# Decoder block on one core: x of later batches loaded in 32x32 blocks instead of turned by TensorE, and the last x1 norms moved into the first FFN batch

## The chip, the cores and the metric

The kernel runs on one core of a Trainium2 chip. The metric is device time in microseconds (us) of one execution. The engines are TensorE (PE; its weight loads are PEld), VectorE (DVE), ScalarE (ACT), GpSimd (POOL) and SyncE (SP), which here only issues DMAs. Each takes its own instructions in order and waits for the others by semaphores.

## The reference

x is (4, 512, 512), ctx is (4, 512, 256), all float32. Three sublayers, each with a residual and a layer norm behind it:

```python
# 1 linear attention with decay, 16 heads of 32, chunks of 128
q, k, v = silu(x @ Wq), silu(x @ Wk), silu(x @ Wv)
o = lightning_attn(q, k, v, log_decay)             # per chunk: masked scores, and a carried state
o = group_rms_norm(o * sigmoid(x @ Wg1 @ Wg2)) * norm_w
x1 = layer_norm(x + o @ Wo)
# 2 attention over ctx: energy = (ctx Wq^T + bq)(ctx Wk^T + bk)^T, softmax of its negative, times x1
x2 = layer_norm(x1 + attention @ x1)
# 3 FFN with fp8-rounded weights
y = (silu(x2 @ gate * gate_scale) * (x2 @ up * up_scale)) @ down * down_scale
out = layer_norm(x2 + y)
```

## The kernel before

**Staging.** Phase 1 does sublayer 1 for the four batches: `first_batch_start`, then a hardware loop over i = 0 to 2 whose body is `heads(i, i+1) + outputs_and_values(i, i+1)`, then `last_batch` for batch 3. Phase 2 does sublayers 2 and 3. Its attention for batch 0 is woven into `last_batch` (the stages named "X"), and this stretch, from the last heads to the first FFN tile, is the passage. Then for each batch `pipeline` runs the FFN in 16 steps f (12 of gate and up products, L881, and 4 of down products, L895), with the attention of the next batch between them (`X_STAGES`). Every engine walks the same list of stages in the same order and does its own part of each, so the lists are the order of each queue.

**Precision.** A float32 operand is split in a high part (a copy by ScalarE to `..._hi`) and a low part (source minus high, by VectorE, `..._lo`), and a product is three matmuls. Wherever a tile is turned, the result passes ScalarE and then VectorE before PE can use it.

**The x of a batch.** SP loads x of batch b+1 into `xy` at stage ("scores", b, 1) (L1135). At ("x", b+1, t), between the values of head group g=2, PE turns tile t by four transposes into a PSUM bank (L1423), ScalarE copies it to `xt_hi` (L1337), VectorE writes `xt_lo` (L1627, one operand in PSUM), and SP loads the same x rows again as residual (L1138). q of the next batch (L1442), in the list right behind scores of g=3, needs all of it.

**A head group g** has these stages: scores (PE L1478), probs (VectorE, mask by `decay`, four instructions, L1641), q and k of the next group (PE L1442, silu by ScalarE L1353), state (PE L1498 from `kn`; VectorE L1651, L1654), values (PE L1402, L1407, four chunks; chunk 1 needs VectorE's state), gate (PE L1505, ScalarE L1374), gated (VectorE: product L1667 and block transpose L1671; ScalarE: square `osq`, L1359), k_turned (PE L1488; ScalarE writes `kn`, L1368, behind `osq`), norm_factors (VectorE sum L1676; POOL power L1280 and scaling of `ogt`, L1282), turned_back (VectorE L1683) and ot of the group before (ScalarE L1380, VectorE L1687, both operands in SBUF). prep rounds a piece of the FFN weights: VectorE L1618 and L1621, POOL L1257 and L1263. POOL also multiplies q by its decay (L1274).

**The end of a batch.** out (PE L1540; L1518 and L1524 in the last batch; VectorE adds the residual, L1694), stats (VectorE L1699 to L1701, POOL L1288 and L1291) and norm (VectorE L1605), for four tiles; SP stores x1 (L1169).

**The passage.** xm is attention times x1 (PE L796), the residual and its statistics (VectorE L1032 to L1037), rstd (POOL L634 and L637) and the norm (L956), which yields `x2n`; x2t turns x2n (PE L811), with a high and a low part. squares are 24 squared pieces of the FFN weights (20 by ScalarE L708, 4 by POOL L650), which PE sums into column norms (L789) for the scales. The first FFN tile waits for x2t of all four tiles.

Of the kernel before, what the change touches and what calls it, by code (L numbers as in the profile page):

```python
# [74 lines left out]
def build(nc, x, ctx_in, ld, wq, wk, wv, wo, wg1, wg2, nw, xwq, xbq, xwk, xbk,
# [15 lines left out]
    with ExitStack() as top:  # L91
# [21 lines left out]
        with ExitStack() as ph:  # L113
# [140 lines left out]
            def heads(b, nb):  # L254

                st = []
                for g in range(G):
# [25 lines left out]
                    st += [("gated", b, g), ("k_turned",) + later, ("norm_factors", b, g), ("prep", b, (1, 3, 4, 6)[g])]  # L283
# [18 lines left out]
            def last_batch():  # L302
# [17 lines left out]
                    ("turned_back", b, g), ("ot_hi", b, g), ("ot_lo", b, g), ("prep", b, 6),  # L320
                    ("out", b, 0), ("X", "squares", 0), ("X", "xm_x2", 0), ("stats", b, 0), ("prep", b, 7), ("prep", b, 8),
                    ("out", b, 1), ("stats", b, 1), ("norm", b, 0), ("X", "squares", 1), ("X", "xm", 1),
                    ("X", "squares", 2), ("X", "xm", 2), ("X", "squares", 3), ("X", "xm", 3),
                    ("out", b, 2), ("stats", b, 2), ("norm", b, 1), ("X", "x2t", 0, 1), ("X", "norms"), ("X", "x2t", 2, 3),
                    ("out", b, 3), ("X", "scales"), ("stats", b, 3), ("norm", b, 2), ("norm", b, 3)]

            def run(eng, stage, x_stage, inner_tile, down_tile, tail=None):
# [11 lines left out]
                if tail is None:  # L339
                    pipeline(eng, x_stage, inner_tile, down_tile)  # L340
                else:
                    pipeline_with_tails(x_stage, inner_tile, down_tile, tail)

            def run_loads(sp, stage, first_loads, later_loads, second_ctx, second_x1, loop):
# [5 lines left out]
                for st in last_batch():  # L350
# [6 lines left out]
                    elif st == ("X", "x2t", 2, 3):  # L357
# [3 lines left out]
                loop()  # L361


        with ExitStack() as ph:
# [33 lines left out]
            y3 = s2("y3", [P, C, D])  # L398
            down_b = s2("down_b", [P, D])
# [1331 lines left out]
```

## Time and profile before

| | |
|---|---|
| three timed runs | 633.28, 633.70, 634.39 us; median 633.7 |
| profiled execution | 634.36 us, of which the span from the first to the last instruction is 632.3 us |
| mean granted TensorE clock | 0.989 of full |
| PE busy | 611.9 us (97%), 4401 matmuls |
| PEld, DVE, ACT, POOL busy | 386.7, 436.3, 221.2, 330.6 us |
| chain that ended last | PE 87%, DVE 4%, ACT 3%, POOL 3%, DMA 1% |

The stages as they lie in the span: start to 31.3 us, the three loop batches to 99.4, 167.5 and 235.6, the last batch of phase 1 with the passage to 319.8, and the FFN of batches 0 to 3 to 402.5, 483.3, 564.2 and the end. Matmul durations in a timeline overlap (each is pipelined with the next), so the distance between starts is what one costs. In a timeline several equal instructions in a row are one row with their count.

### The profile page before, as it was taken

What the parts mean: (1) busy time and instruction counts of PE and PEld (TensorE: products, weight loads), DVE (VectorE), ACT (ScalarE), POOL (GpSimd) and SP (SyncE); (2) the same over time, 40 slices, a digit from 0 to 9 for tenths busy, and PEclk for the clock granted to TensorE, in tenths of its full rate; (3) what the DMA queues carried; (4) which work ended last, traced back from release to release, by engine and by line L of the source; (5) the groups of instructions that cost most, each with busy time, mean ns of one, the idle gap of its engine ahead of it and who ended that gap; (6) DMA issues with size and microseconds to landing.
All of it is one profiled execution on the core that took longest, in us unless ns stands there. A gap on an engine that the chain in (4) does not pass through costs nothing.

```text
span 632.3 us, 11887 instructions
## 1 busy us (share of the span) xinstructions
PE 611.9 (97%) x4401; PEld 386.7 (61%) x4401; DVE 436.3 (69%) x776; ACT 221.2 (35%) x438; POOL 330.6 (52%) x337
## 2 busy tenths in 40 slices
PE   5999999999999999999799999999999999999996
PEld 4776787768867787667655464455654555544444
DVE  4868866886778777887987855678456775565434
ACT  6344331343034312467425611157201472113310
POOL 4179675869576965847743232442324521346333
PEclk9999999999999999999799999999999999999999
DMA  6703312321215114342082145420453000520001
GB/s 204 196 19 102 101 35 100 116 83 45 104 27 168 37 65 120 101 114 56 24 187 40 19 67 101 133 50 14 67 102 122 28 0 1 100 66 34 0 1 66
DMA packets 96927, 47.63 MB, mean 75 GB/s; under 512 B 71808, under 2 KB 80768, under 8 KB 96896
## 3 DMA queue, kind: packets, MB, share of 16 engines
q1 hardware_dynamic: 95696, 46.69, 27.9%
q10 hardware_dynamic: 1200, 0.53, 0.3%
q8 instruction: 18, 0.29, 0.2%
q14 instruction: 13, 0.11, 0.1%
HBM read 35.68 MB, written 11.53 MB: 75 GB/s over the span
## 4 chain that ended last, share of the span: by engine, by line
PE 87%; DVE 4%; ACT 3%; POOL 3%; DMA 1%; issue 1%; SPq 0%; POOLq 0%; DVEq 0%; ACTq 0%
PE bank L881 25%; PE bank L1442 13%; PE bank L895 13%; PE bank L796 8%; PE bank L1453 7%; PE bank L1540 6%; PE bank L1402 3%; PE bank L1478 2%; PE bank L1407 2%; PE bank L811 1%; PE bank L1462 1%; DMA xy<-in_x_dram 1%; PE bank L1423 1%; PE bank L1488 1%; PE bank L1505 1%
## 5 line engine op out<-in xcount | busy, mean ns | idle before, releaser
L881 PE MATMUL bank<-x2t_hi,wgu 128*128 128x512 f16 x384 | 145.7, 379 | 0.0
L881 PE MATMUL bank<-x2t_lo,wgu 128*128 128x512 f16 x384 | 145.5, 379 | 0.0
L665 POOL TENSOR_TENSOR fu_lo<-fu,fu_hi 128x512 f16<-128x512 f32 x48 | 56.1, 1169 | 122.1 <-ACT fu_hi L756 122.0
L895 PE MATMUL bank<-wdn,fu_hi 128*128 128x512 bf16 (+1 forms) x204 | 73.5, 367 | 0.0
L895 PE MATMUL bank<-wdn,fu_lo 128*128 128x512 bf16 (+1 forms) x204 | 73.5, 366 | 0.0
L1280 POOL TENSOR_TENSOR rs<-ss_e,neg_half 128x16 f32<-128x16 f32 x16 | 48.5, 3034 | 40.5 <-DVE ss_e L1678 40.5
L762 ACT ACTIVATE th<-bank,tanh_scale 128x512 f32<-128x512 f32 x48 | 32.9, 686 | 103.1 <-PE bank L881 103.0
L881 PEld LDWEIGHTS bank<-x2t_hi,wgu 128*128 128x128 f16 x384 | 37.5, 98 | 47.1 <-issue 3.8
L881 PEld LDWEIGHTS bank<-x2t_lo,wgu 128*128 128x128 f16 x384 | 37.6, 98 | 42.8
L1257 POOL TENSOR_TENSOR raw<-raw,magic 128x512 f32<-128x512 f32 x36 | 50.8, 1411 | 12.6 <-DVE magic L1621 12.6
L1065 DVE SCALAR_TENSOR_TENSOR tu<-th,bank 128x512 f32<-128x512 f32 x48 | 32.7, 681 | 22.6 <-ACT th L762 22.6
L1070 DVE SCALAR_TENSOR_TENSOR fu<-bank,fuse_scale,tu 128x512 f32<-128x512 f32 x48 | 36.0, 751 | 11.1 <-PE bank L881 9.1
L1641 DVE TENSOR_TENSOR probs<-bank,decay 128x512 f32<-128x512 f32 x64 | 39.6, 681 | 4.0 <-PE bank L1478 4.0
L634 POOL TENSOR_TENSOR ve<-mv,eps_tile 128x1 f32<-128x1 f32 x32 | 9.6, 300 | 49.8 <-DVE mv L1087 36.2
L895 PEld LDWEIGHTS bank<-wdn,fu_hi 128*128 128x128 f16 x204 | 19.9, 98 | 22.1 <-issue 0.8
L1263 POOL TENSOR_TENSOR wgu<-raw,magic 128x512 f32 (+1 forms) x24 | 31.2, 1300 | 3.8 <-POOL raw L1257 3.3
L895 PEld LDWEIGHTS bank<-wdn,fu_lo 128*128 128x128 f16 x204 | 20.0, 98 | 21.3
L756 ACT ACTIVATE fu_hi<-fu 128x512 f16<-128x512 f32 x48 | 29.9, 623 | 5.5 <-DVE fu L1070 5.5
L1687 DVE TENSOR_TENSOR ot_lo<-og,ot_hi 128x512 fp32r<-128x512 f32 x16 | 21.2, 1325 | 11.7 <-ACT ot_hi L1380 11.7
L673 POOL TENSOR_TENSOR y<-y,x2k 128x512 f32<-128x512 f32 x15 | 19.0, 1268 | 17.1 <-DVE y L1108 17.1
L1442 PE MATMUL bank<-xt_hi,wq_hi 128*128 128x512 f32 x64 | 26.4, 413 | 1.2 <-DVE xt_lo L1627 1.2
L796 PE MATMUL bank<-att_hi,x1t_hi 128*128 128x512 f32 x64 | 27.0, 422 | 0.3 <-DVE att_lo L942 0.3
(214 smaller groups left out, 1399.6 us busy)
## 6 DMA issues: line engine op xcount, KB each, us to landing
xy<-in_x_dram SPq DMA_DIRECT2D x32, 256.0 KB, 4.2
x_scratch<-xy SPq DMA_DIRECT2D x16, 256.0 KB, 2.8
x1n<-x_scratch SPq DMA_DIRECT2D x16, 256.0 KB, 3.9
out_dram<-y SPq DMA_DIRECT2D x16, 256.0 KB, 2.0
raw<-in_L_ffn_gate_w_dram SPq DMA_DIRECT2D x12, 256.0 KB, 2.7
raw<-in_L_ffn_up_w_dram SPq DMA_DIRECT2D x12, 256.0 KB, 2.9
raw<-in_L_ffn_down_w_dram SPq DMA_DIRECT2D x12, 256.0 KB, 2.6
x1b<-x_scratch SPq DMA_DIRECT2D x48, 64.0 KB, 2.5
```

Of the source, the lines that this page charges most:

```text
L665: nc.gpsimd.tensor_tensor(fu_lo[:, f, :], fu[:, f % 2, :], fu_hi[:, f, :], ALU.subtract).then_inc(flo_done, 1)
L762: nc.scalar.activation(th[:, f % 2, :], bank[f % 2][:], ACT.Tanh, scale=tanh_scale[:, f:f + 1]).then_inc(th_done, 1)
L796: mm = nc.tensor.matmul(out_, a(k), bb(k), start=(k == 0 and q == 0), stop=(k == len(ks) - 1 and q == 2))
L881: mm = nc.tensor.matmul(bank[first_bank + f % 2][:], wgu[:, w, k, f * P:(f + 1) * P], xt[:, k, :], start=(k + q == 0), stop=(k == K - 1 an ...
L895: mm = nc.tensor.matmul(bank[4 + t % 2 + h][:, cols], fa[:, f, t * P:(t + 1) * P], wdn[:, f, cols], start=(f + q == 0), stop=(f == FT - 1 ...
L1070: nc.vector.scalar_tensor_tensor(out=fu[:, f % 2, :], in0=bank[2 + f % 2][:], scalar=fuse_scale[:, f:f + 1], in1=tu[:, f % 2, :], op0=ALU. ...
L1257: nc.gpsimd.tensor_tensor(piece, piece, magic[:, r % 2, :], ALU.add).then_inc(raw_added, 1)
L1280: nc.gpsimd.tensor_tensor(rs[:, g, :], ss_e[:, g, :], neg_half[:], ALU.pow).then_inc(rs_ready, 1)
L1442: mm = nc.tensor.matmul(bank[n % 2][:], wt["w" + name][:, k, g * P:(g + 1) * P], xt[:, k, :], start=(k + i == 0), stop=(k == K - 1 and i = ...
L1453: mm = nc.tensor.matmul(bank[n % 2][:], xt[:, k, t * P:(t + 1) * P], wt["wv"][:, k, :], start=(k + i == 0), stop=(k == K - 1 and i == 2))
L1540: mm = nc.tensor.matmul(bank[6 + c % 2][:], ot[:, k, c * P:(c + 1) * P], wt["wo"][:, k, :], start=(k + i == 0), stop=(k == K - 1 and i == 2))
L1641: nc.vector.tensor_tensor(probs[:, :, j, :], bank[SC_BANK[j]][:].rearrange("p (c s) -> p c s", c=C), decay[:, g, j, :].unsqueeze(1).to_bro ...
```

## The change

Two things.

**x in blocks.** SP loads x of batch b+1 not as rows but in sixteen pieces, `x_blocks[b, k, q]`, each of 32 partitions and rows of 32 values (128 bytes), so that every 32x32 block lies where its transpose will be. Pieces with k = 0 and 1 are issued at ("scores", b, 0), k = 2 and 3 at ("scores", b, 1). VectorE then turns the blocks of one k in place in one instruction, at the new stages ("x_turn", nb, k): k = 0 behind turned_back of g=1, k = 1 behind gated of g=1, k = 2 ahead of turned_back of g=2, k = 3 behind it. PE does nothing for x any more. ScalarE copies `xyb[:, t]` to `xt_hi` when PE has done k of g=3, VectorE subtracts with both operands in SBUF, and PE waits for them in q of group 0, one k at a time. The residual load waits for xt_lo instead of PE.

**The last x1 norms.** stats and norm of the last batch leave `last_batch` and run in FFN tiles f = 9 to 14 of batch 0 (`LAST_X1`); SP stores their x1 tiles between the x2 stores of that batch. The end of `last_batch` is ordered anew: the attention products run ahead by one tile, out 3 comes behind the column norms and x2t 3 behind out 3. All 24 squares are ScalarE's. `y3` and `down_b` trade places in SBUF with `x1b` and `tb`, and y3 waits for the x1 stores.

```diff
+PA_LATER = C + 2 * G
...
+    x_blocks = x.rearrange("b (r s) (k q e) -> b k q s r e", s=HD, q=J, e=HD)
...
+            xyb = xy[:].rearrange("p t d -> p (t d)").rearrange("p (k n) -> p k n", k=K)
...
             def pa_result(b, n):
-                return PA_USES * (b + 1) + n + 1
+                return PA_USES + PA_LATER * b + n + 1
...
                     st.append(("k",) + later)
+                    if g == 2 and nb is not None:
+                        st.append(("x_turn", nb, 2))
                     if g >= 1:
                         st.append(("turned_back", b, g - 1))
+                    if g in (1, 2) and nb is not None:
+                        st.append(("x_turn", nb, 0 if g == 1 else 3))
...
-                    st += [("gated", b, g), ("k_turned",) + later, ("norm_factors", b, g), ("prep", b, (1, 3, 4, 6)[g])]
+                    st.append(("gated", b, g))
+                    if g == 1 and nb is not None:
+                        st.append(("x_turn", nb, 1))
+                    st += [("k_turned",) + later, ("norm_factors", b, g), ("prep", b, (1, 3, 4, 6)[g])]
...
-                    ("turned_back", b, g), ("ot_hi", b, g), ("ot_lo", b, g), ("prep", b, 6),
-                    ("out", b, 0), ("X", "squares", 0), ("X", "xm_x2", 0), ("stats", b, 0), ("prep", b, 7), ("prep", b, 8),
-                    ("out", b, 1), ("stats", b, 1), ("norm", b, 0), ("X", "squares", 1), ("X", "xm", 1),
-                    ("X", "squares", 2), ("X", "xm", 2), ("X", "squares", 3), ("X", "xm", 3),
-                    ("out", b, 2), ("stats", b, 2), ("norm", b, 1), ("X", "x2t", 0, 1), ("X", "norms"), ("X", "x2t", 2, 3),
-                    ("out", b, 3), ("X", "scales"), ("stats", b, 3), ("norm", b, 2), ("norm", b, 3)]
+                    ("turned_back", b, g), ("ot_hi", b, g), ("ot_lo", b, g), ("prep", b, 6), ("X", "xm_ps", 1),
+                    ("X", "squares", 0), ("X", "xm_x2", 0), ("out", b, 0), ("prep", b, 7), ("X", "xm_ps", 2), ("X", "xm_x2", 1),
+                    ("out", b, 1), ("X", "squares", 1), ("prep", b, 8), ("X", "xm_ps", 3), ("X", "xm_x2", 2),
+                    ("X", "squares", 2), ("out", b, 2), ("X", "xm_x2", 3), ("X", "x2t", 0, 1), ("X", "squares", 3),
+                    ("X", "x2t", 2), ("X", "norms"), ("out", b, 3), ("X", "x2t", 3), ("X", "scales")]
+            LAST_X1 = {9: [("stats", 0)], 10: [("norm", 0), ("stats", 1)], 11: [("norm", 1)], 12: [("stats", 2)],
+                       13: [("norm", 2), ("stats", 3)], 14: [("norm", 3)]}
...
             def pipeline_with_tails(stage, x_stage, inner_tile, down_tile, tail):
...
+                        if i == 0:
+                            for name, t in LAST_X1.get(f, []):
+                                stage(name, B - 1, t)
...
                             for t in range(C):
                                 turn_x2(i + 1, t)
+                                if i == 0 and t != 1:
+                                    stage("norm", B - 1, max(t - 1, 0))
+                        if i == 0:
+                            stage("norm", B - 1, C - 1)
...
-                        for n in range(*share(SQ_ACT, SQ, st[1])):
+                        for n in range(*share(0, SQ, st[1])):
...
+                    if i == 0 and t >= 2:
+                        for old in range(t - 2, 2 * t - 3):
+                            dve.wait_ge(x1_stored[old], 16 + 16 * B)
...
+                def load_x_blocks(b, k):
+                    sp.wait_ge(x1_stored[k], 16 * b)
+                    for q in range(J):
+                        sp.dma_start(xyb[q * HD:(q + 1) * HD, k, :].rearrange("s (r e) -> s r e", e=HD),
+                                     x_blocks[b, k, q]).then_inc(x_blocks_loaded[k], 16)
...
+                            sp.wait_ge(xt_done, xt_read(b, t))
                             load_y(b - 1, t)
...
+                    elif name == "scores" and a[0] < 2 and not isinstance(b, int):
+                        for k in (2 * a[0], 2 * a[0] + 1):
+                            load_x_blocks(b + 1, k)
...
+                            act.wait_ge(pa_ps, pa_result(b - 1, PA_USES - 1))
+                            act.wait_ge(x_turned, K * (b - 1) + t + 1)
+                            nc.scalar.activation(xt_hi[:, t, :], xyb[:, t, :], ACT.Copy).then_inc(xth_done, 1)
...
-                    if name == "x":
+                    if name == "x" and first_batch:
...
+                            if name == "q" and g == 0 and not first_batch:
+                                pe.wait_ge(xt_done, xt_read(b, k))
...
+                    elif name == "x_turn":
+                        k = a[0]
+                        dve.wait_ge(x_blocks_loaded[k], 16 * J * b)
+                        nc.vector.transpose(xyb[:, k, :], xyb[:, k, :]).then_inc(x_turned, 1)
...
+                            nc.vector.tensor_tensor(xt_lo[:, t, :], xyb[:, t, :], f32v(xt_hi[:, t, :]), ALU.subtract
+                                                    ).then_inc(xt_done, 1)
```

## Rows read from the trace of the kernel before

**Rows 1.** Windows; each: us, PE, PEld, DVE, ACT, POOL busy, PEclk, DMA share, GB/s

```profile
99.43:167.51 68.08, 68.02 (x682) 50.19 (x681) 51.41 (x91) 20.74 (x45) 48.64 (x39) 1.00 0.26 81
305.00:319.80 14.80, 10.72 (x127) 8.96 (x126) 12.20 (x27) 6.94 (x13) 10.28 (x15) 0.65 0.26 81
319.80:401.00 81.20, 80.25 (x372) 42.09 (x369) 57.69 (x103) 28.66 (x52) 25.81 (x30) 1.00 0.43 86
```

**Rows 2.** Timeline of PE, heads g=2 and 3: start, duration, instruction

```profile
127.60 0.60 PE L1423 MATMUL bank<-ident,xy 128*128 128x128 f32 x4
128.13 0.43 PE L1402 MATMUL bank<-probs,v 128*32 128x128 f32 x8
...
137.27 0.40 PE L1498 MATMUL bank<-v,kn 128*32 128x32 f32 x24
...
140.54 0.69 PE L1402 MATMUL bank<-probs,v 128*32 128x128 f32 x16
```

**Rows 3.** Timeline of VectorE (DVE), same stretch; brackets: idle before, and releaser

```profile
128.57 0.71 DVE L1683 STREAM_TRANSPOSE og<-ogt 128x512 f32<-128x512 f32 x1 [0.42 <-POOL ogt L1282]
129.21 1.40 DVE L1627 TENSOR_TENSOR xt_lo<-bank,xt_hi 128x512 fp32r<-128x512 f32 x2
131.56 1.18 DVE L1687 TENSOR_TENSOR ot_lo<-og,ot_hi 128x512 fp32r<-128x512 f32 x1 [0.96 <-ACT ot_hi L1380]
...
133.87 0.67 DVE L1667 SCALAR_TENSOR_TENSOR og<-gt,bank 128x512 f32<-128x512 f32 x1
...
140.23 0.53 DVE L1654 SCALAR_TENSOR_TENSOR state<-state,qdec,bank 128x32 f32<-128x32 f32 x2
```

**Rows 4.** Timeline of POOL, same stretch

```profile
129.96 1.28 POOL L1263 TENSOR_TENSOR wgu<-raw,magic 128x512 f32 x1 [0.18 <-POOL raw L1257]
131.20 1.00 POOL L1274 TENSOR_TENSOR qd<-qf,qdec 128x384 f32<-128x384 f32 x1
```

**Rows 5.** Timeline of ScalarE (ACT), same stretch

```profile
135.85 1.02 ACT L1368 ACTIVATE kn<-bank,kdec_t 128x96 f32<-128x96 f32 x4
```

**Rows 6.** Timeline of VectorE, FFN of batch 0

```profile
348.72 1.53 DVE L998 TENSOR_TENSOR x1t_lo<-x1b,x1t_hi 128x512 fp32r<-128x512 f32 x1
```

**Rows 7.** Timeline of POOL, FFN of batch 0

```profile
348.54 1.17 POOL L665 TENSOR_TENSOR fu_lo<-fu,fu_hi 128x512 f16<-128x512 f32 x1 [0.52 <-ACT fu_hi L756]
```

**Rows 8.** Timeline of SP, a loop batch and the passage

```profile
120.38 1.91 SPq L1135 DMA_DIRECT2D xy<-in_x_dram  x4
...
319.85 8.33 SPq L579 DMA_DIRECT2D x1b<-x_scratch  x16
```

**Rows 9.** DMA issues of the page: count, KB each, median us to landing

```profile
x1b<-x_scratch SPq DMA_DIRECT2D x48, 64.0 KB, 2.5
```

**Rows 10.** Timeline of VectorE, passage and FFN of batch 0

```profile
299.46 0.43 DVE L1621 TENSOR_SCALAR magic<-magic 128x512 f32<-128x512 f32 x1
...
306.63 0.68 DVE L1032 TENSOR_TENSOR x2n<-bank,x1n 128x512 f32<-128x512 f32 x1
...
308.43 1.25 DVE L956 TENSOR_SCALAR x2n<-x2n,mv,rstd 128x512 f32<-128x512 f32 x1
...
312.41 0.55 DVE L956 TENSOR_SCALAR x2n<-x2n,mv,rstd 128x512 f32<-128x512 f32 x1 [0.71 <-POOL rstd L637]
...
397.88 0.71 DVE L1046 STREAM_TRANSPOSE tb<-tb 128x512 f32<-128x512 f32 x1 [3.50 <-DMA tb<-x_scratch]
```

**Rows 11.** Timeline of ScalarE, passage

```profile
306.47 4.25 ACT L708 ACTIVATE fu_lo<-wgu 128x512 bf16<-128x512 f16 x8
```

**Rows 12.** Timeline of PE, passage

```profile
306.77 0.66 PE L811 MATMUL bank<-ident,x2n 128*128 128x128 f32 x4 [1.50 <-DVE x2n L956]
```

**Rows 13.** Chain that ended last: start us, us, what

```profile
315.63 4.19 PE bank L1540 x12
...
363.56 2.80 PE bank L796 x12
...
402.46 13.81 PE bank L881 x64
```

More of the change, by code:

```diff
@@ L190, in build @@
             wv_hi_done, wv_lo_done = sem("wv_hi_done"), sem("wv_lo_done")
+            x_blocks_loaded = [sem(f"x_blocks{k}_loaded") for k in range(K)]
+            x_turned = sem("x_turned")
             x_loaded = [sem(f"x{t}_loaded") for t in range(C)]
@@ L341, in run @@
                 else:
-                    pipeline_with_tails(x_stage, inner_tile, down_tile, tail)
+                    pipeline_with_tails(stage, x_stage, inner_tile, down_tile, tail)
             def run_loads(sp, stage, first_loads, later_loads, second_ctx, second_x1, loop):
@@ L356, in run_loads @@
                         second_ctx()
-                    elif st == ("X", "x2t", 2, 3):
+                    elif st == ("X", "x2t", 3):
                         second_x1()
@@ L360, in run_loads @@
                         stage(*st)
-                loop()
+                loop(stage)
         with ExitStack() as ph:
@@ L518, in pipeline, with pipeline_with_tails @@
                 schedule(x_stage, inner_tile, down_tile, B - 1, None)
-            def pipeline_with_tails(x_stage, inner_tile, down_tile, tail):
+            def pipeline_with_tails(stage, x_stage, inner_tile, down_tile, tail):
                 for i in range(B):
@@ L605, in second_x1, with loop @@
                     load_x1_blocks(1)
-                def loop():
-                    sp.wait_ge(x1_ready, B * C)
+                def loop(stage):
+                    sp.wait_ge(wo_ps, 1 + B * C)
                     sp.dma_start(down_b[:], down_s.rearrange("(a n) -> a n", a=1).to_broadcast([P, D])
                                  ).then_inc(down_loaded, 16)
-                    for s in x1_stored:
-                        sp.wait_ge(s, 16 + 16 * B)
                     for i in range(B):
@@ L780, in column_norms @@
                     for n in range(SQ):
[L781 to L784 removed]
+                        pe.wait_ge(sq_act, n + 1)
                         i, f4, k = SQ_ORDER[n] // (3 * K), SQ_ORDER[n] // K % 3, SQ_ORDER[n] % K
@@ L1187, in stage @@
                             load_raw(b + 1, 1)
+                    elif name == "scores" and a[0] < 2 and not isinstance(b, int):
+                        for k in (2 * a[0], 2 * a[0] + 1):
+                            load_x_blocks(b + 1, k)
                     elif name == "scores" and a[0] == 1:
-                        if not isinstance(b, int):
-                            for t in range(C):
-                                load_x(b + 1, t)
-                        else:
+                        if isinstance(b, int):
                             for t in range(C):
@@ L1431, in stage @@
                         n = pa_use(name, g)
-                        if name == "q" and g == 0:
-                            pe.wait_ge(xt_done, xt_read(b, C - 1))
                         if name == "q" and g == G - 1 and isinstance(b, int):
```

46 lines of the change are left out of this document (17 added, 29 removed).

## The prediction

> **What bounds the kernel now.** The windows by stage come first. In a middle loop batch of the first phase TensorE (PE) is busy 68.02 of 68.08 us [rows 1]. So PE looks like the only limit there, and a change that takes work off it looks like pure gain. The timelines of all engines over heads g=2 and g=3 of one batch say something else. The state matmuls that PE starts at 137.27 us need ScalarE's kn, which ended at 135.85 + 1.02 = 136.87 [rows 2, 5]. Values of g=3, chunk 1, inside the group that starts at 140.54 us, need VectorE's state, which ended at 140.23 + 0.53 = 140.76 [rows 2, 3]. The slack is 0.4 us in one place and about 0.1 in the other: PE and the chain from VectorE over ScalarE to PE are both critical, and freed PE time is worth only what that chain lets through. In the passage from attention to FFN, PE is busy 10.72 of 14.80 us at a mean granted clock of 0.65 of full [rows 1]; there it waits for VectorE's normalized x2 [rows 12].
>
> **Part 1, x of batches 1 to 3 in blocks: what goes.** Per batch PE loses four groups of four transposes. The group behind the first starts 0.53 us after it [rows 2]. Four are 2.1 to 2.4 us, three batches 6.4 to 7.1 us off PE.
>
> **What VectorE gets.** Four 32x32-block transposes per batch. turned_back is the same form: 0.71 us, its next instruction 0.64 behind its start [rows 3]; I take 0.72. x_turn 0 (between turned_back and ot_lo of g=1) and x_turn 1 (behind gated 1) stand where VectorE waits for ScalarE to turn a tile round; the like place of g=2 shows 0.96 us of waiting ahead of ot_lo [rows 3]. I cost them at 0, and at 0.7 each without that cover. x_turn 2 and 3 are in g=2, where the idle is 0.42 us for POOL and 0.96 for ScalarE [rows 3]: 1.38 us against 1.44 of turns, so by themselves 0.1 us.
>
> **What the subtracts cost.** xt_lo now reads one operand from PSUM: two from 129.21 take 1.40 us together, although POOL begins an instruction at 129.96 [rows 3, 4]. They don't hold each other up. After the change both operands lie in SBUF. Two rows have that form with POOL busy. x1t_lo, begun at 348.72 under a POOL subtract that ended at 348.54 + 1.17 = 349.71, took 1.53 us: the 0.99 until POOL ended, and 0.54 more [rows 6, 7]. ot_lo, begun at 131.56, took 1.18: 0.64 until POOL's 131.20 + 1.00, and 0.54 more [rows 3, 4]. So such an instruction stands still while a POOL instruction that began before it runs; were it only slowed to half, the 1.53 would be about 1.1. The Trainium skill (SBUF — State Buffer, "SBUF: two separate sides") calls the port pair of the two engines "an exclusive lock, not a bandwidth split"; by that rule, the trace agrees, rival A below holds, and by a split something near rival B.
>
> Worked through from 128.15 us, where VectorE's 0.42 of waiting begins: x_turn 2 to 128.9, turned_back 1 to 129.6, x_turn 3 to 130.35. ScalarE has xt_hi 0 and 1 ready by then, as no PE stands in its way. xt_lo 0 begins at 130.35 while POOL runs 129.96 to 131.24 [rows 4] and ends at 131.85. POOL's next product, waiting since 131.24, takes its 1.00 us, to 132.85, and xt_lo 1 stands behind it to 133.45. ot_lo 1, xt_lo 2 and 3, with POOL idle, end at 135.3. There gated 2 starts, not at 133.87 [rows 3]: 1.45 us late. At unchanged distances hang from it its turn, osq and kn (end 138.3, not 136.87), and the norm factors, probs 3 and state 3 (end 142.2, not 140.76). PE, 2.1 to 2.4 us early at g=2, stands in q of the next batch for xt_lo 2 and 3, and then for kn to 138.3, 1.05 us later than now; in values 3, chunk 1, it waits for VectorE's state and is 1.45 late. Behind that point PE has no idle time in the batch [rows 1], so nothing is made up. **Loop: 3 x 1.45 = +4.35 us.**
> Bounds. If xt_lo 1 gets in ahead of POOL, gated 2 is 0.6 late: +1.8 in all. If POOL is never in the way (five subtracts of 0.62 from 130.35), gated 2 is 0.4 early: -0.2 to -0.4 a batch, -0.6 to -1.2. If VectorE holds nothing, -6.4 to -7.1. I take the first, since the POOL instructions stand at just that place in the trace and hang on VectorE work that doesn't move.
>
> **The loads.** Sixteen 64 KB transfers replace four of 256 KB. Sixteen such ones of x1b take SP 8.33 us to issue, 0.52 each [rows 8], and land 2.5 us after issue [rows 9]. Blocks 2 and 3 are issued where x is loaded now, from 120.38 us [rows 8]: block 2 lands by 120.4 + 4 x 0.52 + 2.5 = 125.0 and block 3 by 127.1; x_turn 2 and 3 want them at 128.2 and 129.6. Hidden, with 2.5 us to spare; beyond that each us late is a us per batch. The raw loads behind them on SP go out up to 2.3 us later, and their pieces are prepared only a head later. The y loads wait for xt_lo instead of PE, some 3 us later, and are used only at out 0. Zero.
> The Trainium skill (DMA: Bandwidth & Descriptors, "Why small descriptors are slow") speaks against 128-byte pieces from HBM; rival F has its mechanism.
>
> **Part 2, the passage.** Two stats and one norm of the last batch's x1 leave VectorE ahead of x2n 3, two and three go from behind. POOL's four squares go to ScalarE (4.25/8 = 0.53 us each [rows 11]), which now has 24. PE's products run without a gap until 306.77 - 1.50 = 305.27 as before [rows 12], but with twelve matmuls at 2.80 us and three at 0.7 [rows 13] out 0 is done 2 x 2.80 + 2 x 0.7 = 7.0 us ahead of that, at 298.3. VectorE behind it: two preps of 0.9, three groups of add, stats and aggregate of 1.8 (306.63 to 308.43), two adds of 0.7, norms of 0.5, or 1.25 under POOL [rows 10]. Two of the four norms meet POOL's prep pairs (1.3 each instruction [rows 4]), up to 1.6, and the last waits 0.7 for its rstd [rows 10]: 1.8 + 5.4 + 1.4 + 2 x 0.5 + 2 x 1.6 + 0.7 = 13.5, so x2n 3 is ready at 311.8, now 312.96. But prep 8 now comes behind out 1 and ends on POOL at about 307.5, and nine squares need it. Three of them, x2t_hi 0 and 1 and the last six are 4.8 + 1.1 us, to 313.5 with signals. PE's column norms end at about 314.1, and out 3 follows. Its twelve matmuls took 4.19 us at the lower clock, not 2.80 [rows 13]; PE again has several us with little to do ahead, so I take 4.5 to 5.1. Then comes x2t 3 (four transposes, 0.5 to 0.9), which out 3 covers no longer: its x2t_hi, x2t_lo and their signals are 1.4 us of PE idle. FFN starts at 320.5 to 321.5, now 315.63 + 4.19 = 319.82. **Passage: +1.0 us.** At full clock it would be 314.1 + 2.8 + 0.5 + 1.4 = 318.8, -1.0. Bounds -1.0 to +1.7.
>
> **Part 3, x1 norms in FFN tiles 9 to 14 of batch 0.** Four stats (0.9) and four norms (0.5 to 1.25) are some 6 us of VectorE, which is busy 57.69 of 81.20 us there [rows 1]: 23.5 idle in 16 tiles, 1.5 a tile against 1.0 wanted. SP stores the four tiles between the x2 stores, so the reload for which VectorE waits 3.50 until 397.88 [rows 10] may come 1 us later; with the 2.1 us of work behind it that is 401.0, and FFN of the next batch starts at 402.46 [rows 13]. POOL's four pairs are under 4 us beside 25.81 busy in 81.20 [rows 1]. The wait of y3 for the stores finds them done. 0, at most +0.5.
>
> **Sum.** Span 632.3 + 4.35 + 1.0 = 637.65. Around the span of the profiled run lie 634.36 - 632.3 = 2.06, and the median of the runs is 0.66 under that run: 639.0 us.
>
> **The rivals.**
> A, the forecast: 639.0, chance 0.40.
> B, only one subtract is held by POOL: 633.7 + 1.8 + 1.0 = 636.5, chance 0.22. No row shows what comes first when both engines ask.
> C, the other side: POOL's raw and qd fall a us away from the subtracts, and the clock is up at out 3: -0.6 - 1.0, 632.1, chance 0.10. It decides from gated 2 at 133.9 us of this batch. Against it: POOL's place, as above.
> D, VectorE holds PE nowhere: 633.7 - 7.1 = 626.6, chance 0.08. Against it the slack of 0.4 and 0.1 us [rows 2, 3, 5].
> E, C's gain in the loop and B's or A's passage cancel: 633.7, chance 0.08.
> F, blocks 2 and 3 land 1 to 2 us past 128.2 (128-byte pieces beside raw loads), or PE's 2.3 us of idle time ahead of state lets the clock fall in the loop: 1 to 2 us a batch more than A, 642 to 645, chance 0.12.
>
> **How the numbers follow.** The three runs spread over 1.1 us, so 0.2% (1.3 us) is about what can be told from no change. Faster is C and D, 0.18; same E, 0.08; slower A, B and F, 0.74. The range leaves out D and most of F: 632.0 to 641.5. A and B alone span 634.5 to 640.
>
> **What would show it.** Right: a loop batch of 68.7 to 69.6 us with about 2 us of PE idle ahead of the state matmuls (L1498) of g=3, ended by ScalarE's kn; xt_lo 0 and 1 at 1.2 to 1.6 us; a granted clock below 1 at out 3, and 1.4 us of PE idle ahead of the first FFN tile. Wrong: a batch of 66 to 67 us, or every xt_lo at 0.65 us. VectorE waiting for a DMA at x_turn would be F. FFN starting no later, counted from the start of the last batch, would undo part 2.

## The result, and the profile after

The changed kernel takes 640.1 us (median of 5 runs, 639.5 to 641.2) against 633.7; the ratio is 1.0101, 95% interval 1.0087 to 1.0115. The forecast was 639.0 in a range of 632.0 to 641.5, with 0.74 on slower. The span of the profiled execution is 637.4 us, before 632.3: 5.1 us are to be found. The medians are 6.4 us apart, since the profiled execution lies 0.7 us above the median before and 0.6 below it after; what follows explains the 5.1 us of this pair.

| | before | after |
|---|---|---|
| span, mean granted clock | 632.3 us, 0.989 | 637.4 us, 0.99 |
| PE busy | 611.9 us (97%) | 608.2 us (95%) |
| DVE busy | 436.3 us | 445.5 us |
| chain that ended last, PE / DVE | 87% / 4% | 73% / 17% |

PE has 3.7 us less to do and the kernel is 5.1 us longer; in the chain VectorE has gained what PE has lost. The timelines of PE give each stage's length, from its first matmul to that of the next stage. The lengths of all profiles stand in one table, since the experiments are read from it too (us; a loop batch from its first q, an FFN batch from its first gate product; the last column names the loop batch in which the granted clock fell):

| kernel | loop 1, with set-up | loop 2 | loop 3 | last batch and passage | FFN 0 | FFN 1 | clock fell in |
|---|---|---|---|---|---|---|---|
| before | 87.21 | 68.07 | 68.10 | 84.23 | 82.62 | 80.87 | none |
| after | 89.43 | 69.00 | 69.01 | 84.39 | 82.62 | 82.04 | 1 |
| after, again | 88.66 | 70.15 | 69.01 | 84.58 | 82.60 | 81.89 | 2 |
| part 1 only | 88.65 | 69.00 | 70.14 | 83.86 | 82.59 | 80.88 | 3 |
| parts 2 and 3 only | 87.74 | 68.08 | 68.11 | 84.65 | 82.60 | 83.58 | none |
| prep 3 later | 92.24 | 74.20 | 72.96 | 84.93 | 82.62 | 82.12 | 1, 2 and 3 |
| turns 2, 3 left out | 89.28 | 68.78 | 68.79 | 84.44 | 82.61 | 82.21 | 1 |
| norms early | 89.28 | 69.01 | 69.02 | 85.73 | 82.61 | 80.88 | 1 |
| x2t 3 first | 88.67 | 68.99 | 70.20 | 82.94 | 82.62 | 82.34 | 3 |
| parts 2 and 3, mended | 87.15 | 68.10 | 68.10 | 83.79 | 82.61 | 81.06 | none |
| prep 3 later, third buffer | 87.15 | 67.66 | 67.67 | 85.30 | 82.62 | 81.94 | none |
| all mended | 87.17 | 67.67 | 67.67 | 83.96 | 82.63 | 80.87 | none |
| all mended, turn 3 earlier | 87.00 | 67.37 | 67.38 | 83.91 | 82.61 | 80.87 | none |
| the same, prep 4 later | 87.73 | 68.22 | 68.21 | 83.05 | 82.62 | 80.88 | none |

After against before: the loop 2.22 + 0.93 + 0.91, the passage 0.16, FFN of batch 1 1.17; with the first q 0.22 sooner and an end 0.08 shorter that is the 5.1 us.

**A loop batch.** Windows, the answer to [rows 1]:

```profile
101.27:170.27 69.00, 66.51 (x665) 48.33 (x664) 54.93 (x95) 20.49 (x45) 49.53 (x39) 1.00 0.30 80
```

PE is busy 66.51 us of 69.00: 1.5 us less than before, and 2.5 us of waiting where there was none. (By the distances of starts in the kernel before, the sixteen transposes were 2.2 us; where the other 0.7 went was not looked into.) The waits of PE in that stretch (waited for; us in total, times, longest):

```profile
PE bank L1516 <- ACT kn L1389: 1.9, 1, 1.9
PE bank L1460 <- DVE xt_lo L1649: 0.3, 1, 0.3
PE bank L1423 <- DVE state L1680: 0.2, 1, 0.2
```

What makes kn late is seen in VectorE's timeline of heads g=2, the answer to [rows 3]. This batch began 2.00 us later than before's, so take 2.00 off to lay the times over those rows:

```profile
130.09 0.70 DVE L1644 STREAM_TRANSPOSE xy<-xy 128x512 f32<-128x512 f32 x1
130.72 0.67 DVE L1709 STREAM_TRANSPOSE og<-ogt 128x512 f32<-128x512 f32 x1
131.31 0.67 DVE L1644 STREAM_TRANSPOSE xy<-xy 128x512 f32<-128x512 f32 x1
131.90 2.34 DVE L1649 TENSOR_TENSOR xt_lo<-xy,xt_hi 128x512 fp32r<-128x512 f32 x2
134.17 1.49 DVE L1713 TENSOR_TENSOR ot_lo<-og,ot_hi 128x512 fp32r<-128x512 f32 x1
135.58 1.28 DVE L1649 TENSOR_TENSOR xt_lo<-xy,xt_hi 128x512 fp32r<-128x512 f32 x2
136.78 0.68 DVE L1693 SCALAR_TENSOR_TENSOR og<-gt,bank 128x512 f32<-128x512 f32 x1
```

And POOL's in the same stretch, the answer to [rows 4]:

```profile
130.51 1.29 POOL L1273 TENSOR_TENSOR raw<-raw,magic 128x512 f32<-128x512 f32 x1
131.98 1.72 POOL L1279 TENSOR_TENSOR wgu<-raw,magic 128x512 f32 x1 [0.18 <-POOL raw L1273]
133.65 1.46 POOL L1290 TENSOR_TENSOR qd<-qf,qdec 128x384 f32<-128x384 f32 x1
```

The last two subtracts, with POOL idle from 133.65 + 1.46 = 135.11, take 1.28 us together. The first two take 2.34 and ot_lo 1.49: against subtracts with POOL idle that is 1.9 us of standing still, and POOL's wgu is stretched too, from 1.28 [rows 4] to 1.72. gated starts at 136.78 - 2.00 = 134.78, which is 0.91 us later than at 133.87 [rows 3], and that is the length that the batch gained.

**The clock.** In one loop batch, not in all, the wait costs more than itself. Windows of the first batch, last columns PEclk, DMA share, GB/s:

```profile
68.00:72.00 4.00, 2.31 (x31) 1.91 (x32) 3.23 (x8) 2.04 (x6) 2.27 (x1) 0.89 0.37 130
72.00:76.00 4.00, 4.00 (x37) 2.34 (x38) 3.90 (x8) 0.63 (x2) 3.74 (x4) 0.68 0.00 0
```

PE was idle for 1.8 us ahead of the same state matmuls, worked again from 69.69, and some 1.4 us later the granted clock fell to its lower level (1.2 GHz) for a few us: 1.1 us on top. That the wait brings the fall is an inference from which profiles have it (see the account of the prediction below).

**FFN of batch 1.** VectorE's timeline around its start, at 406.45 in the chain, where before has 402.46 [rows 13]:

```profile
403.56 0.54 DVE L1623 TENSOR_SCALAR xy<-xy,mv,rstd 128x512 f32<-128x512 f32 x1
404.02 0.69 DVE L1725 BATCH_NORM_STATS2 bst<-xy 128x6 f32<-128x512 f32 x1
...
408.45 1.48 DVE L1623 TENSOR_SCALAR xy<-xy,mv,rstd 128x512 f32<-128x512 f32 x1 [1.49 <-POOL rstd L1307]
409.85 0.68 DVE L1120 TENSOR_TENSOR y<-bank,down_b 128x512 f32<-128x512 f32 x1
...
411.73 0.68 DVE L1074 SCALAR_TENSOR_TENSOR tu<-th,bank 128x512 f32<-128x512 f32 x1
```

The last x1 norm waits 1.49 us for its rstd, which POOL makes behind the rstd of y, whose statistics VectorE finishes only then, and runs 1.48. The addition of down 3 stands behind it, 3.4 us after FFN's start in the chain; before it was 0.1 us after. VectorE is 2.6 us late from there (first tu), until PE waits for ct_lo and starts its product at 421.25, 14.96 us after the first gate product instead of 13.79:

```profile
421.25 0.50 PE L805 MATMUL bank<-ct_hi,xw_hi 128*128 128x512 f32 x1 [0.80 <-DVE ct_lo L1002]
```

**The passage.** Chain that ended last, the answer to [rows 13]:

```profile
313.78 1.12 PE bank L820 x4
314.90 2.54 PE bank L798 x96
317.44 4.26 PE bank L1558 x12
```

and PE's first FFN tile:

```profile
323.67 0.39 PE L890 MATMUL bank<-x2t_hi,wgu 128*128 128x512 f16 x1 [1.53 <-DVEq L1068]
```

The last batch began 3.84 us later, so FFN starts at 319.83 on before's scale; there its first matmul began at 319.67.

### The profile page after: what moved, and what is told of

The parts are those of the page before. It is cut to its first block, busy times and chain, and to the rows that moved or that the text cites. A ratio compares the mean times of both kernels' runs of the same rounds, so it can differ in the third digit from the quotient of the medians.

```text
span 637.4 us, 11903 instructions
## 1 busy us (share of the span) xinstructions
PE 608.2 (95%) x4345; PEld 382.1 (60%) x4353; DVE 445.5 (70%) x788; ACT 222.5 (35%) x442; POOL 329.3 (52%) x333
## 4 chain that ended last, share of the span: by engine, by line
PE 73%; DVE 17%; ACT 5%; issue 4%; DMA 1%; DVEq 0%; POOLq 0%; POOL 0%; ACTq 0%
PE bank L890 24%; PE bank L904 13%; PE bank L805 9%; PE bank L1471 7%; PE bank L1558 6%; PE bank L1460 6%; DVE probs L1667 3%; DVE ot_lo L1713 2%; PE bank L1423 1%; DVE ogt L1697 1%; PE bank L1428 1%; DVE og L1693 1%; PE bank L820 1%; PE bank L1480 1%; DVE magic L1636 1%
## 5 line engine op out<-in xcount | busy, mean ns | idle before, releaser
L904 PE MATMUL bank<-wdn,fu_hi 128*128 128x512 bf16 (+1 forms) x196 | 70.5, 366 | 0.0
L1279 POOL TENSOR_TENSOR wgu<-raw,magic 128x512 f32 (+1 forms) x24 | 32.5, 1355 | 3.8 <-POOL raw L1273 3.3
L1460 PE MATMUL bank<-xt_hi,wk_hi 128*128 128x512 f32 x64 | 27.0, 423 | 0.0
```

The costliest lines, as they stand in the source:

```text
L904: mm = nc.tensor.matmul(bank[4 + t % 2 + h][:, cols], fa[:, f, t * P:(t + 1) * P], wdn[:, f, cols], start=(f + q == 0), stop=(f == FT - 1 ...
L1460: mm = nc.tensor.matmul(bank[n % 2][:], wt["w" + name][:, k, g * P:(g + 1) * P], xt[:, k, :], start=(k + i == 0), stop=(k == K - 1 and i = ...
```

## The experiments

**Part 1 alone.** The kernel before with x in blocks; `last_batch`, the squares, the SBUF order and the norms stay. Against the changed kernel:

```diff
...
-                    ("X", "x2t", 2), ("X", "norms"), ("out", b, 3), ("X", "x2t", 3), ("X", "scales")]
...
+                    ("out", b, 2), ("stats", b, 2), ("norm", b, 1), ("X", "x2t", 0, 1), ("X", "norms"), ("X", "x2t", 2, 3),
+                    ("out", b, 3), ("X", "scales"), ("stats", b, 3), ("norm", b, 2), ("norm", b, 3)]
...
-                            for name, t in LAST_X1.get(f, []):
-                                stage(name, B - 1, t)
```

> Part 1 of the change alone (x loaded in blocks and turned by VectorE; the passage and the last x1 norms stay as in the kernel before). My reading of the two traces: the three loop batches of the changed kernel take 70.2, 69.0 and 69.0 us against 68.1, which is +3.8, and nothing else of the change lies there, so this kernel should take 633.7 + 3.8 = 637.5 us (636.9 to 638.1), with batches of the same length as in the changed kernel and FFN batch 1 at 80.9 us. Rival, that the two parts depend on each other (the loop's loss is partly given back by idle time in the passage that it may use): 636.9 or less, with a shorter passage.

637.9 us, ratio 1.0057 (1.0043 to 1.0071); in the same session the kernel before took 634.3. Batches of 69.00, and one of 70.14. The theory's range holds. The last batch with the passage is 0.37 us shorter, a small piece of the rival.

**Parts 2 and 3 alone.** `last_batch`, `LAST_X1`, squares and SBUF order as changed; x by TensorE. Against the changed kernel:

```diff
-                        nc.vector.transpose(xyb[:, k, :], xyb[:, k, :]).then_inc(x_turned, 1)
...
+                            mm = nc.tensor.transpose(bank[x_bank(b, t)][:, k * P:(k + 1) * P],
                                                      xy[:, t, k * P:(k + 1) * P], ident[:])
```

> Parts 2 and 3 alone (the passage's new order and the x1 norms inside FFN batch 0; x of later batches still turned by TensorE). If the traces are read rightly, the passage is worth nothing, FFN batch 0 +0.1 and FFN batch 1 +1.2 us: 633.7 + 1.3 = 635.0 us (634.5 to 635.5), loop batches at 68.1. Rival, the working of the prediction: passage +1.0 and part 3 nothing, 634.7 as well, but then FFN batch 1 would be at 80.9 us and the passage a microsecond longer; the trace tells the two apart, not the time.

637.6 us, ratio 1.0057 (1.0043 to 1.0071): 2.6 us over what was expected. The passage is 0.4 longer, loop batches 2 and 3 have no loss, and FFN of batch 1 has 2.7 us, not 1.2. (Loop 1 with the set-up is 0.5 longer: PE waits 0.70 us for qf in the set-up of this execution, and not in those of before and of the mended kernel.) The waits of PE in FFN of batch 1:

```profile
PE bank L881 <- DVE fu L1070: 1.4, 1, 1.4
PE bank L796 <- DVE ct_lo L993: 0.8, 1, 0.8
```

The mechanism is the same norm, but VectorE came to it later, because the reload of the last x2 tile did; before, the wait was 3.50 us and ended at 397.88 [rows 10]:

```profile
399.99 0.71 DVE L1046 STREAM_TRANSPOSE tb<-tb 128x512 f32<-128x512 f32 x1 [4.72 <-DMA tb<-x_scratch]
...
406.89 1.48 DVE L1608 TENSOR_SCALAR xy<-xy,mv,rstd 128x512 f32<-128x512 f32 x1 [1.49 <-POOL rstd L1294]
```

That turn stands 3.2 us ahead of the first gate product here and 4.4 before. SP issued the reload 3.6 us after the last x2 store's issue ended here, and 2.0 us in the changed kernel; why the stores took longer wasn't tried. The late reload alone costs little: in the run with both mends, below, VectorE waits 4.64 us at the same place and the turn stands 3.3 us ahead, but with the norms out of the way FFN of batch 1 is only 0.2 us longer. It is the two together that cost 2.7.

**Prep 3 a group later.** The changed kernel with this edit, which takes POOL's raw and wgu out from under the subtracts.

```diff
-                    st += [("k_turned",) + later, ("norm_factors", b, g), ("prep", b, (1, 3, 4, 6)[g])]
+                    st += [("k_turned",) + later, ("norm_factors", b, g)]
+                    st += [("prep", b, r) for r in ((1,), (3,) if nb is None else (), (4,) if nb is None else (3, 4), (6,))[g]]
```

> The changed kernel with one step moved: in the loop batches, prep 3 (VectorE's two magic operations and GpSimd's raw add and wgu subtract) goes from the end of head group 1 to the end of head group 2, ahead of prep 4. GpSimd then has no raw or wgu operation while VectorE does its two-operand subtracts. Theory (such an operation of GpSimd holds the subtract): the first two xt_lo take about 1.3 us in all, not 2.34, ot_lo keeps only what qd costs it, the gated step of group 2 comes 1.1 to 1.9 us sooner and the batch is 67.9 to 68.1 us: 640.1 - 2.8 = 637.3 us, or down to 636.2 if the clock no longer falls in the first batch. Rival 1 (the length is the sum of VectorE's own work, GpSimd matters not): 640.1 within 0.4. Rival 2 (two preps in a row delay norm_factors, q_decay and the loads of raw, so the time is lost in group 3): 640 to 643.

651.9 us, ratio 1.0277 (1.0253 to 1.0301). The time went against the theory and the trace for it:

```profile
134.45 1.25 DVE L1650 TENSOR_TENSOR xt_lo<-xy,xt_hi 128x512 fp32r<-128x512 f32 x2
135.62 0.68 DVE L1714 TENSOR_TENSOR ot_lo<-og,ot_hi 128x512 fp32r<-128x512 f32 x1
136.22 1.28 DVE L1650 TENSOR_TENSOR xt_lo<-xy,xt_hi 128x512 fp32r<-128x512 f32 x2
137.42 0.68 DVE L1694 SCALAR_TENSOR_TENSOR og<-gt,bank 128x512 f32<-128x512 f32 x1
...
150.21 1.11 DVE L1637 TENSOR_SCALAR magic<-raw 128x512 uint32<-128x512 uint32 x1 [5.10 <-DMA raw<-in_L_ffn_up_w_dram]
```

Every subtract takes 0.6 us once POOL is away, and gated comes 33.4 us after the batch's start instead of 35.5. But raw has two buffers: the load for prep 5 waits for prep 3, and VectorE, whose turn back and gated step of g=3 stand behind prep 5, waits 5.10 us; kn is late by it, PE waits 3.4 us for it in each batch, and the clock falls in all three. That is rival 2, which named the loads of raw, but its 640 to 643 us were some 9 too low.

**The turns of blocks 2 and 3 left out.**

```diff
-                        nc.vector.transpose(xyb[:, k, :], xyb[:, k, :]).then_inc(x_turned, 1)
+                        if k >= 2:
+                            dve.sem_inc(x_turned, 1)
+                        else:
+                            nc.vector.transpose(xyb[:, k, :], xyb[:, k, :]).then_inc(x_turned, 1)
```

> The changed kernel without the VectorE turns of blocks 2 and 3 of x in the loop (only their semaphore is raised; the right half of the contraction then reads x unturned, so this part of the computation is left out). Takes 1.34 us of VectorE work out of the stretch ahead of the gated step of group 2. If the lock by GpSimd sets the time (GpSimd's raw add runs 130.51 to 131.80 in the trace, so the first subtract could start no sooner than 131.8 against 131.90 now): 0.0 to 0.2 us a batch, 639.6 to 640.1. If the sum of VectorE's work sets it: 0.9 to 1.3 us a batch until TensorE's own 68.1 is the floor, 636.2 to 637.4.

639.5 us, ratio 1.0091 (1.0077 to 1.0105), a batch 0.22 us shorter. PE still waits 1.87 us for kn. VectorE and POOL:

```profile
130.91 2.80 DVE L1652 TENSOR_TENSOR xt_lo<-xy,xt_hi 128x512 fp32r<-128x512 f32 x2
133.62 1.49 DVE L1716 TENSOR_TENSOR ot_lo<-og,ot_hi 128x512 fp32r<-128x512 f32 x1
```

```profile
130.19 1.28 POOL L1273 TENSOR_TENSOR raw<-raw,magic 128x512 f32<-128x512 f32 x1
131.65 1.50 POOL L1279 TENSOR_TENSOR wgu<-raw,magic 128x512 f32 x1 [0.18 <-POOL raw L1273]
```

1.34 us of work is gone and the first two subtracts take 2.80 instead of 2.34, because the first now begins under POOL's raw. The place of POOL's instructions sets the time, not the sum of VectorE's.

**The last x1 norms a tile earlier.**

```diff
-            LAST_X1 = {9: [("stats", 0)], 10: [("norm", 0), ("stats", 1)], 11: [("norm", 1)], 12: [("stats", 2)],
-                       13: [("norm", 2), ("stats", 3)], 14: [("norm", 3)]}
+            LAST_X1 = {9: [("stats", 0)], 10: [("norm", 0), ("stats", 1)], 11: [("norm", 1), ("stats", 2)],
+                       12: [("norm", 2), ("stats", 3)], 13: [("norm", 3)]}
```

> The changed kernel with the last x1 norms one FFN tile earlier each: stats 2 behind norm 1 (tile 11), norm 2 and stats 3 in tile 12, norm 3 in tile 13, so that no norm stands between VectorE's additions of down tiles 2 and 3. Theory (norm 3, which waits 1.49 us for GpSimd's rstd and then runs 1.48 us at the end of FFN batch 0, keeps the addition of down 3 and the first tu and fu of FFN batch 1 waiting, and through fu TensorE's weights and ct_lo): FFN batch 1 goes from 82.0 back to 80.9 us, 640.1 - 1.2 = 638.9 us (638.4 to 639.3). Rival (the stores of x1 and the loads queued on SyncE behind them are what costs): FFN batch 1 stays at 82.0 and the time at 640.1 within 0.4.

639.5 us, ratio 1.008 (1.0066 to 1.0094), a little over the expected range. FFN of batch 1 is at 80.88, as before the change: the norm was the cause, for SP's stores stayed. The passage of this execution is 1.34 us longer than that of the changed kernel, although its instructions are the same ones. Chosen rows of PE, first the changed kernel, then this one:

```profile
317.30 0.77 PE L1558 MATMUL bank<-wo_hi,ot_hi 128*128 128x512 f32 x1
...
320.38 0.40 PE L1558 MATMUL bank<-wo_lo,ot_hi 128*128 128x512 f32 x1
```

```profile
317.12 0.77 PE L1558 MATMUL bank<-wo_hi,ot_hi 128*128 128x512 f32 x1
...
321.96 0.63 PE L1558 MATMUL bank<-wo_hi,ot_lo 128*128 128x512 f32 x1
```

Out 3 starts within 0.2 us of the same time; in one execution the clock comes back in the seventh of its twelve matmuls, in the other it stays low to the end.

**x2t 3 ahead of out 3.**

```diff
-                    ("X", "x2t", 2), ("X", "norms"), ("out", b, 3), ("X", "x2t", 3), ("X", "scales")]
+                    ("X", "x2t", 2), ("X", "norms"), ("X", "x2t", 3), ("out", b, 3), ("X", "scales")]
```

> The changed kernel with x2t 3 ahead of out 3 in the passage, as the kernel before has it, so that out 3 covers ScalarE's and VectorE's work on x2t 3 and TensorE's 1.53 us of idle ahead of the first FFN tile. Theory: minus 1.4 to 1.5 us, 638.7 us. Rival (the clock gives it back: out 3 then runs at the low clock as before, or the idle time moves to x2t 3, whose x2n is ready only by then): 0 to minus 0.5, 639.6 to 640.1.

638.1 us, ratio 1.0068 (1.0054 to 1.0081). The passage is 1.45 us shorter than in the first profile of the changed kernel, and the first FFN tile starts without idle time. The order is worth about that, but one pair of profiles doesn't give its size, since the clock moves the passage too: with and without this order it is 83.96 against 85.30 in the kernels with the third buffer, and 83.79 against 84.65 with parts 2 and 3 alone, so 0.9 to 1.45 us in three pairs.

**Parts 2 and 3 with both mends.**

> Parts 2 and 3 alone, with both mends (norms one tile earlier, x2t 3 ahead of out 3). The unmended kernel of parts 2 and 3 lost 0.4 us in the passage and 2.7 us in FFN batch 1 against the kernel before. Theory: FFN batch 1 back to 80.9 (minus 2.7) and the passage minus 1.4: 637.6 - 4.1 = 633.5 us (632.9 to 634.3), 0.8 us less than the kernel before in the same session. Rival (part of the 2.7 is SyncE's stores of x1 between the turns of x2, which stay): 634.5 to 635.5.

633.4 us (11 runs) against 634.4, ratio 0.9987 (0.9978 to 0.9996). FFN of batch 1 is at 81.06, so SP's stores, which stay, cost at most 0.2 us there.

**Prep 3 a group later with a third buffer.** A third piece for raw and magic, so that the load of prep r waits only for prep r - 3.

```diff
+            prepx = s1("prepx", [P, 2, 512])
...
-                    sp.wait_ge(prep_done, n + 1 if r == 0 else n)
+                    sp.wait_ge(prep_done, 1 if isinstance(b, int) and r < 3 else n - 1)
...
-                        dve.wait_ge(prep_done, n if r == 0 else n - 1)
+                        dve.wait_ge(prep_done, n - min(r, 2))
```

> The changed kernel with prep 3 at the end of head group 2 as before in the run of prep 3 later, but with a third buffer for raw and for magic, so that the load for prep 5 no longer waits for prep 3 to end: it was this wait of VectorE (5.10 us at 150.2 us, for raw's DMA) that lost 4 to 5 us a batch there, while the subtracts took 1.25 us for two against 2.34, ot_lo 0.68 against 1.49, and the gated step of group 2 stood 33.4 us from the batch's start against 35.5 (34.6 in the kernel before). Theory: with that gain and without the wait, a batch of 67.3 to 68.3 us: 640.1 - 3 x 1.2 - 1.1 (no fall of the clock) = 635.4 us, range 634.5 to 637.5. Rival (GpSimd, with two preps in a row, now holds ot_lo of group 2 and the gated step of group 3, or is itself late with qd): 638 to 642.

635.1 us (11 runs), ratio 1.0015 (1.0006 to 1.0024). A batch takes 67.66 us, and the clock falls in none:

```profile
99.06:166.72 67.66, 66.12 (x665) 48.46 (x664) 51.79 (x95) 20.44 (x45) 49.09 (x39) 1.00 0.30 81
```

VectorE is busy 3.1 us less than in the changed kernel, with the same 95 instructions. So the loop's loss was this one meeting with POOL. The third buffer alone wasn't tried, but VectorE never waits for raw in loop batches 2 and 3 of the changed kernel, so it had no wait there to take away. Against the kernel before a batch is 0.4 us shorter, not by the 2.1 to 2.4 us of PE work that I counted as freed. Whether x in blocks gives these 0.4 us isn't shown: the move of prep 3 wasn't tried on the kernel before, where a POOL instruction holds ot_lo too [rows 3, 4]. Most of the rest is the waiting that PE still has:

```profile
PE bank L1425 <- DVE probs L1669: 0.7, 1, 0.7
PE bank L1518 <- ACT kn L1391: 0.6, 1, 0.6
PE bank L1425 <- DVE state L1682: 0.2, 1, 0.2
```

**Everything together, and the changed kernel again.**

> The whole change with the three mends together: prep 3 at the end of head group 2 with a third buffer, the last x1 norms one FFN tile earlier, x2t 3 ahead of out 3. If the three are independent: 635.1 - 1.1 (FFN batch 1 from 81.9 to 80.9 us) - 1.5 (the passage) = 632.5 us (631.8 to 633.2), under the kernel before (634.4) by 1.9. Rival (the mends use the same slack: what the loop gains moves GpSimd's and VectorE's work into the passage): 633.5 to 635.

632.0 us (631.5 to 632.8) against 634.4, ratio 0.996 (0.9947 to 0.9974): within the range expected of independent mends.

> The changed kernel itself once more, unaltered, beside the mended ones. Its passage took 84.4 us in its first profile, but 85.7 in the run with early norms, whose instructions up to the first FFN tile are the same; there the low clock began earlier. Theory (when the clock falls, in the passage and in one of the three loop batches, differs from execution to execution of the same instructions): 639 to 641.2 us, three batches of 69.0 of which one is a microsecond longer, and a passage of 84.4 or of 85.7. Rival (the clock falls at the same places in each execution of one kernel): 70.2, 69.0, 69.0 and 84.4 again.

640.3 us, ratio 1.0094 (1.0081 to 1.0108). The long batch is the second now: the place of the fall changes from execution to execution. The passage is 84.58, close to the first profile's; the 85.7 of the run with early norms didn't come again.

**Turn 3 straight behind turn 2.**

```diff
                     if g == 2 and nb is not None:
-                        st.append(("x_turn", nb, 2))
+                        st += [("x_turn", nb, 2), ("x_turn", nb, 3)]
...
-                    if g in (1, 2) and nb is not None:
-                        st.append(("x_turn", nb, 0 if g == 1 else 3))
+                    if g == 1 and nb is not None:
+                        st.append(("x_turn", nb, 0))
```

> The same with one step more: the VectorE turn of block 3 of x straight behind that of block 2, ahead of the turn back of group 1, which waits 0.49 us for GpSimd's ogt in the trace (128.23) while the turn stands behind it. The first xt_lo would begin at 129.0 instead of 129.46 and the gated step 0.45 us sooner; TensorE waits 0.62 us for kn, 0.68 for probs and 0.24 for the state there. Theory (this chain of VectorE holds TensorE): 0.4 to 0.9 us a batch, 632.5 - 1.5 = 631.0 us (630 to 631.5). Rival (the waits of group 3 hang on GpSimd's two preps in a row, not on the gated step): under 0.3 us in all, 632.3.

631.8 us (630.9 to 632.1), ratio 0.9953 (0.994 to 0.9967), the fastest of all, though not told apart from the run of all mends by time, and above the expected 630 to 631.5. A batch is 0.30 us shorter, where 0.4 to 0.9 were expected: kn's wait fell from 0.62 to 0.33, that for probs only from 0.68 to 0.66.

**Prep 4 behind the state of g=3.**

```diff
-                        st.append(("prep", b, (2, 5)[g // 2]))
+                        st += [("prep", b, r) for r in ((2,), (4, 5) if nb is not None else (5,))[g // 2]]
...
-                    st += [("prep", b, r) for r in ((1,), (3,) if nb is None else (), (4,) if nb is None else (3, 4), (6,))[g]]
+                    st += [("prep", b, r) for r in ((1,), (3,) if nb is None else (), (4,) if nb is None else (3,), (6,))[g]]
```

> The kernel of the last run but one (whole change, mends, turn 3 earlier) with prep 4 of the loop moved from the end of head group 2 to head group 3, behind the state and ahead of prep 5. In that kernel VectorE's four magic operations (135.13 to 136.73 us) stand ahead of probs 3, and TensorE waits 0.66 us for probs and 0.24 for the state there, of 1.25 us of waiting left in a batch of 67.4 us. Theory: VectorE's order at this one place still holds TensorE, and the two operations taken from it (0.85 us) give 0.6 to 0.9 us a batch: 631.8 - 2.2 = 629.6 us (629.2 to 630.2), TensorE waits only for kn. Rival (the same work behind the state delays the turn back, the gated step of group 3 and its kn, so the wait moves there): 631 to 632.5.

633.3 us (11 runs), ratio 0.9987 (0.9978 to 0.9996), a batch 0.85 us longer: the rival's mechanism, at 0.8 us over its range. VectorE behind the state:

```profile
139.40 0.73 DVE L1638 TENSOR_SCALAR magic<-raw 128x512 uint32<-128x512 uint32 x1
140.16 1.38 DVE L1641 TENSOR_SCALAR magic<-magic 128x512 f32<-128x512 f32 x1
141.46 1.53 DVE L1638 TENSOR_SCALAR prepx<-prepx 128x512 uint32<-128x512 uint32 x1
143.02 1.12 DVE L1641 TENSOR_SCALAR prepx<-prepx 128x512 f32<-128x512 f32 x1
144.07 0.70 DVE L1711 STREAM_TRANSPOSE og<-ogt 128x512 f32<-128x512 f32 x1
```

and PE:

```profile
149.45 0.50 PE L1482 MATMUL bank<-xt_hi,wg_a 128*128 128x512 f32 x1 [1.33 <-ACT kn L1391]
```

The wait for probs is gone, but the four operations, some 0.43 us each with POOL idle [rows 10], take 4.7 us beside POOL's raw, wgu and qd, and kn of the next batch is late instead.

## Why the prediction was right or wrong

**What bounds the kernel: right.** PE at 68.02 of 68.08 us was not the only limit, and the chain over gated and kn took what PE gave up. The long wait is where it was put, L1498 then, L1516 now, 1.9 us against "about 2 us".

**The loop, +4.35: the term was too large, and something else filled it.** The step that failed is "xt_lo 0 begins at 130.35 while POOL runs 129.96 to 131.24". The three turns ahead of it take 0.6 us each in the timeline, not the 0.72 that I took, so xt_lo 0 began at 129.90 on that scale, 0.08 us ahead of POOL's wgu, and wasn't held; xt_lo 1 was held by wgu, and ot_lo, which I had free, by qd. A batch lost 0.93 us, not 1.45; 2.8 us in three, which is nearer to rival B's 1.8 than to the forecast's 4.35. The mechanism stands: with POOL away every subtract takes 0.6 us, and with the turns gone the subtracts wait longer. By the Trainium skill (SBUF — State Buffer, "SBUF: two separate sides"), whichever of the two starts first keeps the shared port pair for its whole instruction; the trace agrees, as wgu, begun 0.08 us behind xt_lo 0, took 1.72 us instead of 1.28. That 0.08 us would decide which engine this is, the sum couldn't know. I should have given the length of the turns by the distance of starts over several in a row.

**The clock in the loop: in a rival, not in the sum.** The second half of rival F happened, at 1.1 us once in three batches instead of 1 to 2 in each. In six profiles with some 1.9 us of idle ahead of the state matmuls, exactly one batch has it, and in seven with at most 1.3 us at one place, none has; in the one with 3.4 us at another place all three have it. That is what ties the fall to the wait; no run changed the wait alone. 0.93 x 3 + 1.1 = 3.9 us (3.84 by the start of the last batch), near 4.35 for the wrong reason.

**The loads and turns 0 and 1: right.** VectorE waits for no block, 64 KB pieces land in 2.5 us, and turns 0 and 1 move nothing: gated of g=1 stands 22.0 us behind the batch's first q, as before.

**The passage, +1.0: right in its parts, and the execution moved it.** x2n 3 was ready at 314.98 - 3.84 = 311.1 (311.8 foretold), out 3 began at 313.5 (314.1) at the low clock, with 4.26 us (4.5 to 5.1), and 1.53 us of idle (1.4) stand ahead of FFN. The profile has +0.16, since the clock came back in the middle of out 3. With the clock low to its end, as in the run of early norms, the same instructions are 1.3 us longer, +1.5. So the term is a matter of how long the clock stays low: six executions with this order of the passage and both parts of the change have 84.39, 84.44, 84.58, 84.93, 85.30 and 85.73, which is +0.2 to +1.5. That x2t 3 should go first, as the kernel before has it, was in my own sum as a loss of 1.4 us; the runs give back 0.9 to 1.45.

**Part 3 at 0, at most 0.5: wrong.** It is +1.2 us, and 2.7 in the other kernel. The failed step is the division of VectorE's 23.5 idle us over 16 tiles. The work fitted; its place didn't. Norm 3 stood between the additions of down 2 and 3, waiting for a rstd that POOL makes behind the y of the FFN, with the next batch's first tu and fu behind it. I had looked at SP's queue and at the wait of y3, not at VectorE's own queue. One tile earlier it costs nothing.

**The sum.** 4.35 + 1.0 + 0 = 5.35 us of span was foretold and 5.1 came, as 3.8 + 0.2 + 1.2 less 0.1: a good total, by luck, from two terms too large and one left out. The median of the runs is 1.1 us over the forecast, since the profiled execution, 0.7 us above the median before, lies 0.6 below it after.

## What to carry to other kernels

Freed time on a full engine is worth only the slack of the next chain: here 0.4 us of 2.1 to 2.4 in a batch with the loop's mend, and 0.7 with turn 3 earlier as well. When an operand moves from PSUM to SBUF, lay VectorE's and GpSimd's timelines over each other, since the two then take turns; moving one pair of GpSimd's instructions (with a third buffer, so that no load hangs on it) was worth 5 us of 640, about 1.1 of them by the clock. And work that "fits into idle time" must be placed by what stands behind it in its queue: ask of each moved instruction what it waits for, and who is next.

## What the runs showed of the hardware

- VectorE's tensor_scalar from SBUF to SBUF is held by GpSimd as well: the magic operations take 0.43 us alone and 1.38 and 1.53 beside GpSimd's work, while block transposes take 0.7 either way. Beside VectorE operations with two SBUF inputs, the Trainium skill (SBUF — State Buffer, "SBUF: two separate sides") names those in a two-port performance mode as ones that GpSimd can hold. That tensor_scalar is held here agrees with it; which mode it ran in no trace shows.
- After under 2 us of PE idle (1.9 ahead of the state matmuls) the granted clock fell to its lower level in one loop batch of three in each of six profiles, the first, second or third by execution, and in the other two it stayed up behind the same wait. The fall costs 1.1 us here.
- Stores and reload of one x2 tile through DRAM kept VectorE waiting 3.2, 3.5, 4.6 and 4.7 us at the same place of four kernels.
